# Log decay of an mLSTM attention as one stacked matmul per tile, with gates summed straight into transposed rows

## What was changed

- The high and low parts of a and of the running maximum are stacked on the 128 rows of one operand, four tile pairs q, so that the log decay of a tile is one float32r matmul behind the bf16 mask, in place of four behind one.
- PE sums the gates straight into transposed rows (`to_rows`): 16 matmuls for the input gate, 16 with a triangle for the negative log forget gate. The cumulative sum, its copies and its transposition go.
- The gate bias is a matmul ahead of the gates, and ACT takes the absolute value from PSUM.
- v is centred by a matmul with a projection (`centred_v`), behind the gates on PE, and ACT copies it in place (`place_v`); DVE did this with a reduction and two subtractions.
- ACT writes the constant halves of the operands, takes most of the masked q (`q_diag`), and makes the first two w_hi. Its first `rsqrt_guess` moves ahead of both context copies.
- The first two w_lo move from POOL to DVE: one ahead of `weigh(7)`, the other ahead of `mixed_stats(0, 6)`. wc moves from DVE to POOL.
- Fillers: behind the context transposes 1 in place of 2, behind those of q none in place of 3, behind the gates none in place of 5, one new between the two `to_rows`.

```diff
@@ log_decay, on PE @@
-                pk = pick_r[:, j].rearrange("p b t -> p (b t)")
-                wide_a = lambda t: t[:, NH * j:NH * j + NH, None].to_broadcast([128, NH, S])
-                pe.matmul(o, ident_r[:], wide_a(a_hi), start=True, stop=False)
-                pe.matmul(o, ident_bf[:], later_bf[:, None, :].to_broadcast([128, NH, S]), start=False, stop=False)
-                pe.matmul(o, ident_r[:], wide_a(a_lo), start=False, stop=False)
-                pe.matmul(o, pk, topx_hi[:].rearrange("p h s -> p (h s)"), start=False, stop=False)
-                pe.matmul(o, pk, topx_lo[:].rearrange("p h s -> p (h s)"), start=False, stop=True
+                pe.matmul(o, ident_bf[:], later_bf[:, None, :].to_broadcast([128, NH, S]), start=True, stop=False)
+                if n < 2:
+                    pe.wait_ge(s["a_aside"], 2 * n + 2)
+                if n % 2 == 0:
+                    pe.wait_ge(s["v_topside"], n // 2 + 1)
+                pe.matmul(o, a_side[:, j % 4, j // 4].rearrange("p b t -> p (b t)"),
+                          top_side[:, j % 4].rearrange("p h s -> p (h s)"), start=False, stop=True
                           ).then_inc(s["t_l"], 1)
@@ PE, behind the gates @@
-            pe.matmul(ps[:, 6, 0:64], tri[:], logf[:].rearrange("p j h -> p (j h)"), start=True, stop=True
-                      ).then_inc(s["t_cs"], 1)
-            pe.matmul(ps[:, 0, 0:64], a_blk[:].rearrange("p b c -> p (b c)"), eye2[:], start=True, stop=True
-                      ).then_inc(s["t_at"], 1)
             scores(0)
-            pe.matmul(ps[:, 1, 0:64], c_blk[:].rearrange("p b c -> p (b c)"), eye2[:], start=True, stop=True
-                      ).then_inc(s["t_ct"], 1)
+            centred_v(range(4), 5).then_inc(s["t_v"], 1)
...
+            def to_rows(blk_t, by_time, first, last):
+                for q in range(4):
+                    for r in range(4):
+                        m = pe.matmul(ps[32 * r:32 * r + 32, 6, 64 * q:64 * q + 64],
+                                      blk_t[:, q].rearrange("p a b h -> p (a b h)"), by_time, start=first and q == 0,
+                                      stop=last, skip_group_check=True)
+                return m
+
+            to_rows(ig_blk, eye2[:], True, False)
+            warm(FILL_LN)
+            to_rows(nl_blk, tri2[:], False, True).then_inc(s["t_at"], 1)
...
+            centred_v((4, 5), 7)
             log_decay(0)
+            centred_v((6, 7), 7).then_inc(s["t_v"], 1)
             log_decay(1)
...
@@ ACT, in the loop over the tiles @@
                 decay(n)
-                if n == 0:
+                if n == 1:
+                    place_v(1, 7)
+                if n == 2:
                     act.wait_ge(s["t_em"], 2)
...
+                if n in (2, 3):
+                    q_diag(1, n - 2)
+                if n in (3, 5):
+                    w_high(n // 2 - 1)
@@ DVE, in the loop and behind it @@
-            centre_v(1)
             weigh(0)
+            top_rows(1, 2)
             weigh(1)
-            q_diag(1, 0)
-            q_diag(1, 1)
+            top_rows(2, 2)
+            weigh(2)
+            top_rows(3, 2)
+            weigh(3)
...
             weigh(6)
+            first_w_low(0)
             weigh(7)
...
             norms_out(1, 5)
+            first_w_low(1)
             mixed_stats(0, 6)
```

More of the change, by code:

```diff
@@ L121, in build @@
         mr0 = sb("mr0", [128, NT])
-        vsum = sb("vsum", [128, NT, NH])
-        vmean = sb("vmean", [128, NT, NH])
         v2 = sb("v2", [128, NT, NH, 2, UW])
-        gates = sb("gates", [128, NT, 16])
         absf = sb("absf", [128, NT, NH])
         ef = sb("ef", [128, NT, NH])
+        ig_blk = sb("ig_blk", [128, 4, 2, 2, NH])
+        neg = sb("neg", [128, NT, NH])
         lnf = sb("lnf", [128, NT, NH])
[L129 to L139, removed]
+        nl_blk = sb("nl_blk", [128, 4, 2, 2, NH])
+        a_parts = sb("a_parts", [128, 4, S], F32R)
+        top = sb("top", [128, 4, S])
+        top_parts = sb("top_parts", [128, 4, S], F32R)
         em = sb("em", [128, 4, 2, NH])
@@ L307, in _ @@
                                pattern=[[-1, 128]], channel_multiplier=1).then_inc(s["c_ident"], 1)
-            for t in (tri, e8, head_of_row):
+            for t in (tri2, e8):
                 k.mark(pool.memset(t[:], 1.0))
@@ L315, in _ @@
             pool.tensor_tensor(eye2[:], ident[:, 0:S], ident[:, S:128], ALU.add).then_inc(s["c_small"], 1)
[L317 to L327, removed]
+            pool.tensor_scalar(nid[:], ident[:, 64:96], -1.0, None, ALU.mult).then_inc(s["c_small"], 1)
             k.then(pool.affine_select(out=e8[:], in_=e8[:], compare_op=ALU.is_ge, fill=0.0, base=0,
@@ L335, in _ @@
             pool.tensor_tensor(e2[:], e4[:, 0:2], e4[:, 2:4], ALU.add).then_inc(s["c_small"], 1)
-            pool.affine_select(out=head_of_row[:], in_=head_of_row[:], compare_op=ALU.is_equal, fill=0.0, base=0,
-                               pattern=[[-1, NH], [-NH, 16]], channel_multiplier=1).then_inc(s["c_masks"], 1)
-            pool.wait_ge(s["c_masks"], 1)
+            pool.wait_ge(s["c_small"], 3)
             for b in range(2):
[L342 to L345, removed]
+                rows = slice(64 * b, 64 * b + 64)
+                for n, (t, fill) in enumerate(((tri2, 0.0), (later_bf, NEG))):
+                    pool.affine_select(out=t[rows], in_=t[rows], compare_op=ALU.is_ge, fill=fill, base=0,
+                                       pattern=[[1, S]], channel_multiplier=-1).then_inc(s["c_masks"], 1)
+                    pool.wait_ge(s["c_masks"], 2 * b + n + 1)
+            pool.wait_ge(s["c_zero"], 1)
             for b in range(2):
                 pool.memset(v2[64 * b:64 * b + 64, :, :, b, DH:DH + 1], 1.0).then_inc(s["c_v2zero"], 1)
+            pool.wait_ge(s["c_v2zero"], 2)
+            pool.wait_ge(s["ld_gate"], 64)
+            pool.tensor_tensor(wc[:], wg[:, 1], wg[:, 2], ALU.add).then_inc(s["p_wc"], 1)
             def first_norm(half):
@@ L389, in _ @@
             act.wait_ge(s["c_ident"], 1)
-            act.activation(ident_r[:], ident[:], ACT.Copy).then_inc(s["a_id"], 1)
             act.activation(ident_bf[:], ident[:], ACT.Copy).then_inc(s["a_id"], 1)
+            act.wait_ge(s["v_h8"], 2)
+            act.activation(a_side[64:128].rearrange("p q a b t -> p q (a b) t"),
+                           m4[64:128, None, :, None].to_broadcast([64, 4, 4, S]), ACT.Copy).then_inc(s["c_sides"], 1)
+            for q in range(4):
+                act.activation(top_side[0:64, q], h8[0:64, :, None].to_broadcast([64, NH, S]), ACT.Copy
+                               ).then_inc(s["c_sides"], 1)
             def rsqrt_guess(u, k, n):
@@ L415, in _, with q_diag, place_v @@
                                ACT.Copy).then_inc(s["a_q"], 1)
-            act.wait_ge(s["v_absf"], 1)
+            def q_diag(half, h):
+                act.wait_ge(s["a_q"], 2)
+                act.wait_ge(s["c_small"], 3)
+                for jp in range(2):
+                    j2 = slice(4 * jp + 2 * half, 4 * jp + 2 * half + 2)
+                    act.activation(qd[:, j2, :, h], q_t[:, j2], ACT.Copy, scale=e2[:, h:h + 1]
+                                   ).then_inc(s["a_qd"], 1)
+            def place_v(a, bank):
+                act.wait_ge(s["t_v"], a + 1)
+                act.wait_ge(s["c_v2zero"], 2)
+                for b in range(2):
+                    rows = slice(64 * b, 64 * b + 64)
+                    act.activation(v2[rows, 4 * a:4 * a + 4, :, b, 0:DH],
+                                   ps[rows, bank, :].rearrange("p (j h d) -> p j h d", h=NH, d=DH), ACT.Copy
+                                   ).then_inc(s["a_v2"], 1)
+            q_diag(0, 0)
+            act.wait_ge(s["t_gates"], NT)
+            act.activation(absf[:], ps[:, 4, 0:128].rearrange("p (j g) -> p j g", g=16)[:, :, 0:8], ACT.Abs
+                           ).then_inc(s["a_abs"], 1)
+            act.wait_ge(s["a_abs"], 1)
             act.activation(ef[:], absf[:], ACT.Exp, scale=-1.0).then_inc(s["a_exp"], 1)
@@ L420, in _ @@
             act.activation(lnf[:], ef[:], ACT.Ln, bias=1.0).then_inc(s["a_ln"], 1)
[L421 to L435, removed]
+            place_v(0, 5)
+            act.wait_ge(s["t_at"], 1)
+            act.activation(a_parts[0:64].rearrange("p q t -> p (q t)"), ps[0:64, 6, 0:256], ACT.Copy
+                           ).then_inc(s["a_aparts"], 1)
+            act.wait_ge(s["v_alo"], 1)
+            act.wait_ge(s["v_h8"], 2)
+            for a in range(2):
+                for b in range(2):
+                    act.activation(a_side[0:64, :, a, b], a_parts[0:64].bitcast(F32), ACT.Copy,
+                                   scale=m4[0:64, 2 * a + b:2 * a + b + 1]).then_inc(s["a_aside"], 1)
             def decay(j):
@@ L442, in decay, with w_high @@
                 act.activation(dec[:, j % 2, :], ps[:, j % 2, :], ACT.Exp).then_inc(s["a_dec"], 1)
+            def w_high(slot):
+                act.wait_ge(ld_raw[slot], 32)
```

(179 more changed lines are left out.)

107 lines of the change are left out of this document (37 added, 70 removed).

## What the kernel has to compute

```python
ig = concat(q, k, v) @ igate_kernel + igate_bias
fg = concat(q, k, v) @ fgate_kernel + fgate_bias
cs = cumsum(log_sigmoid(fg))                       # over the 64 times
log_D = where(tril, cs[t] - cs[s] + ig[s], -inf)
m = max(log_D, over s);  D = exp(log_D - m)
C = (q @ k.T / sqrt(16)) * D
h = (C / (max(abs(sum(C)), exp(-m)) + 1e-6)) @ v   # then a layer norm per head, times outnorm_weight
x = x + h
n = layer_norm(x);  x = x + n + (n @ mix_w + mix_b)
n = layer_norm(x);  top-2 router over 8 experts, each silu(n @ w1 + b1) @ w2 + b2, combined and added
```

## The kernel as it stood

| | |
|---|---|
| median of 3 runs | 162.51 us (162.25 to 164.55) |
| profiled execution | 163.01 us |
| its span | 161.3 us |
| PE busy | 148.3 us (92%) |
| DVE busy | 121.6 us (75%) |
| ACT busy | 95.6 us (59%) |
| POOL busy | 32.7 us (20%) |
| granted PE clock | 0.997 of full |
| chain that ended last | PE 56%, DVE 22%, ACT 11%, issue 7% |

### Its profile

One profiled execution on the slowest core, in us unless ns is written; L12 is line 12 of the kernel. 1 busy time (PEld: TensorE's weight loads), 2 busy tenths in 40 slices (PEclk: granted clock), 3 DMA queues, 4 the chain that ended last, 5 costly groups with the idle time before them and its releaser, 6 DMA issues.

```text
span 161.3 us, 2649 instructions
## 1 busy us (share of the span) xinstructions
PE 148.3 (92%) x927; PEld 109.5 (68%) x927; DVE 121.6 (75%) x267; ACT 95.6 (59%) x132; POOL 32.7 (20%) x42
## 2 busy tenths in 40 slices
PE   7978799998999899699999899899899899999970
PEld 2465567777478567478888688688687688688850
DVE  6869779695988768837667957948958957958791
ACT  4063532341464979975777777767768768668600
POOL 3650005502064000000802302303203205000000
PEclk9999999999999999999999999999999999999998
DMA  4994000440000000001998220310400000000006
GB/s 119 235 221 128 2 4 0 134 130 0 2 0 6 0 0 0 0 0 22 415 415 327 69 65 0 94 40 0 113 17 0 0 0 0 0 0 2 0 0 130
DMA packets 11540, 10.84 MB, mean 67 GB/s; under 512 B 1749, under 2 KB 10242, under 8 KB 11274
## 3 DMA queue, kind: packets, MB, share of 16 engines
q1 hardware_dynamic: 10474, 10.19, 21.9%
q10 hardware_dynamic: 1056, 0.52, 1.2%
HBM read 10.15 MB, written 0.56 MB: 66 GB/s over the span
## 4 chain that ended last, share of the span: by engine, by line
PE 56%; DVE 22%; ACT 11%; issue 7%; DVEq 1%; ACTq 0%
DVE h_lo L866 11%; PE ps L1263 6%; PE ps L1265 6%; PE ps L1264 5%; PE ps L1093 5%; PE ps L1005 4%; PE ps L1012 4%; ACT h_hi L518 4%; PE ps L1186 4%; PE ps L1187 4%; PE ps L1188 4%; DVE part_all L918 2%; PE ps L1074 2%; ACT h_f L514 2%; PE ps L1152 2%
## 5 line engine op out<-in xcount | busy, mean ns | idle before, releaser
L866 DVE TENSOR_TENSOR h_lo<-h_f,h_hi 128x1024 fp32r<-128x1024 f32 x30 | 43.4, 1448 | 13.9 <-ACT h_hi L518 13.9
L514 ACT ACTIVATE h_f<-ps,b_now 128x1024 f32<-128x1024 f32 x30 | 33.6, 1121 | 22.7 <-PE ps L1188 17.4
L360 POOL TENSOR_TENSOR w_lo<-raw,w_hi 128x1024 fp32r<-128x1024 f32 x8 | 20.2, 2528 | 86.2 <-DVE w_hi L688 86.2
L518 ACT ACTIVATE h_hi<-ps,b_now 128x1024 fp32r<-128x1024 f32 x30 | 33.3, 1111 | 0.0
L1263 PE MATMUL ps<-h_hi,w_hi 128*128 128x512 f32 x64 | 26.1, 408 | 2.0 <-DVE h_lo L866 2.0
L1186 PE MATMUL ps<-n_hi,w_hi 128*128 128x512 f32 x64 | 25.5, 398 | 1.4 <-ACT h_hi L518 1.4
L1265 PE MATMUL ps<-h_lo,w_hi 128*128 128x512 f32 x64 | 25.3, 396 | 0.0
L1187 PE MATMUL ps<-n_hi,w_lo 128*128 128x512 f32 x64 | 25.2, 394 | 0.0
L1264 PE MATMUL ps<-h_hi,w_lo 128*128 128x512 f32 x64 | 25.2, 393 | 0.0
L1188 PE MATMUL ps<-n_lo,w_hi 128*128 128x512 f32 x64 | 25.0, 390 | 0.0
L1263 PEld LDWEIGHTS ps<-h_hi,w_hi 128*128 128x128 f32 x64 | 12.0, 188 | 6.9 <-DVE h_lo L866 4.1
(11 more groups left out here) (188 smaller groups left out, 194.6 us busy)
## 6 DMA issues: line engine op xcount, KB each, us to landing
raw<-in_L_ffn_w SPq DMA_DIRECT2D x16, 256.0 KB, 3.1
comb_all<-comb_dram SPq DMA_DIRECT2D x1, 3072.0 KB, 12.3
comb_all<-comb_dram SPq DMA_DIRECT2D x1, 1024.0 KB, 5.3
comb_all<-in_ctx ACTq DMA_DIRECT2D x2, 256.0 KB, 5.2
comb_all<-in_x SPq DMA_DIRECT2D x2, 256.0 KB, 4.4
x<-in_x SPq DMA_DIRECT2D x2, 256.0 KB, 5.6
out<-y SPq DMA_DIRECT2D x4, 128.0 KB, 2.5
onw<-n_L_xattn_outnorm_weight SPq DMA_DIRECT2D x1, 64.0 KB, 3.6
```

What stands on the lines that cost most here:

```text
L360: pool.tensor_tensor(w_lo[:, slot, :], raw[:, slot, :], w_hi[:, slot, :].bitcast(F32), ALU.subtract).then_inc(s["p_wlo"], 1)
L514: act.activation(h_f[:, g % 2, :], src, ACT.Silu, bias=bias)
L518: act.activation(h_hi[:, g % 4, :], src, ACT.Silu, bias=bias).then_inc(s["a_hi"], 1)
L866: dve.tensor_tensor(h_lo[:, g % 4, :], h_f[:, g % 2, :], h_hi[:, g % 4, :].bitcast(F32), ALU.subtract).then_inc(s["v_lo"], 1)
```

## A guess before measuring

PE was taken to bound the tile loop, leaning on ACT and DVE after the change. Terms: -2.4 (loop) - 0.9 - 0.7 (ahead) + 1.0 (behind) = -3.0 us, so 159.5 us, range 157.0 to 162.0 us.

## On the chip

Run time went up by 2.4%.

| | before | after |
|---|---|---|
| median | 162.38 us (4 runs, 162.02 to 164.55) | 167.04 us (4 runs, 164.69 to 171.97) |
| profiled execution | 163.01 us | 167.07 us |
| its span | 161.3 us | 165.4 us |
| mean granted PE clock | 0.997 | 0.943 |
| PE / DVE / ACT / POOL busy | 148.3 / 121.6 / 95.6 / 32.7 us | 152.1 / 118.7 / 105.2 / 26.6 us |

The kernel became slower: the ratio is 1.0236, with a 95% interval of 1.0126 to 1.0346, so it is slower, and whether by more than 2% stays open. The ratios in this text leave out executions more than 1.5% above the fastest of the same kernel. The executions of the changed kernel differ by the granted clock: their spans are 163.0, 165.3, 165.4 and 170.2 us at a mean clock of 0.964, 0.942, 0.943 and 0.895. So about 104 us of span go with one whole unit of clock (7.2 us over 0.069).

A forecast was written before the change was run, and what follows sets the result against it.

The forecast's parts named there:

- PE is the bound in the loop, 2.37 us per tile, and the change takes 0.65 us of it away.: Tile loop: PE's chain of 2.37 us per tile falls to 1.7 us; the loop takes 17.2 us, 2.4 us saved.
- the forecast's strongest way to the other side: In the loop ACT's queue stalls every second tile, saving nothing; tail loses 1.5 us; clock falls without fillers; 164 us.
- The new work in the queues of ACT and DVE holds the loop.: Tile loop: ACT gets some 5 us, DVE side rows and a 1.45 us w_lo, so only 2.4 us are saved.
- Ahead of the loop 1.6 us are gained.: Before the first exponential: 0.9 us from inverse root and wc moves, 0.7 us from gates to first exponential.
- The second w_lo on DVE loses 1.0 us behind the loop.: Behind the loop: it takes 1.45 us on DVE ahead of statistics almost on the chain; 1.0 us lost.

The follow-up runs named there:

- dense loop: The changed kernel with three unused 512-column matmuls ahead of each log decay from the third tile on: 164.77 us, ratio to before 1.0143.
- the thinned kernel before: The kernel before, without the change, with three of the five matmuls of each log decay left out: 164.33 us against 162.78, ratio 1.009.

## Review

### Why the prediction was wrong

I forecast 159.5 us (157.0 to 162.0) from 162.5, and the kernel took 167.0 us. The main cause is PE's granted clock. The change takes three of five matmuls of 512 columns out of each tile's log decay, and in the loop that is left the clock falls from 1.00 to 0.50 for 10 us (0.53 on average from 23 to 34 us), then for shorter times at 41 and 54 us. Runs in both directions show it. Three unused 512-column matmuls put into each log decay from the third tile on brought the profiled clock from 0.943 to 0.998 and the span from 165.4 to 161.9 us. With the low parts of the first two experts' weights (w_lo) made on POOL in both, as before, the same unused matmuls brought the ratio to before from 1.0134 (1.0072 to 1.0196) to 1.002 (0.9992 to 1.0047). Three of five left out of the kernel before, with nothing else of the change, dropped its clock to 0.957 and made it slower by 0.9% (0.5% to 1.3%), though PE there also had 1.8 us idle ahead of the fall.

Point by point:

- **PE is the bound in the loop, 2.37 us per tile, and the change takes 0.65 us of it away.** This holds for the work: in the changed kernel a tile at full clock is 1.05 us of values and 0.55 us of log decay. The step that failed is that I multiplied times taken at clock 1.00 into a loop that doesn't get that clock. Where the forecast had 17.2 us for the loop, 2.4 us saved, it took 22.7 us, 3.2 us lost. Of the 5.5 us between the two the first dip costs 4.4 us, an estimate: 11.4 us of chain where full clock needs 7.0.
- **The clock falls for want of fillers, in the forecast's strongest way to the other side.** The clock was named, as the smaller part of a case worth 4% of the chances, and tied to the fillers that the change takes out. With the fillers of before put back the clock was 0.937 and the kernel took 168.3 us. The matmuls that kept the clock up weren't called fillers: they were the log decay itself. The Trainium skill, "TensorE: Matmul & The Clock Gate", Part 1, says that a monitor sets the clock by how busy PE has been, between a half and full rate only. The two levels agree with the 0.50 and 1.00 of these rows; busy in the sense of the profile doesn't explain it, as PE's row shows 11.00 us of 11 in both kernels.
- **The new work in the queues of ACT and DVE holds the loop.** In one place above all: DVE's first w_lo keeps PE waiting for 1.37 us ahead of the last values, 0.42 us before. I priced it at 1.45 us by a subtraction of the same size, and it took 1.97 us beside POOL's x_mid. ACT wasn't the bound: its exponentials still waited for PE, 5.6 us in all, in seven of eight tiles.
- **Ahead of the loop 1.6 us are gained.** Right in kind and too small: the first exponential moved from 20.71 to 18.20 us, 2.5 us.
- **The second w_lo on DVE loses 1.0 us behind the loop.** From the fillers behind the loop to the second half of the router the changed kernel takes 20.66 us, and the one before took 17.63: 3.0 us lost. 1.5 us of them are the 19 fillers, in part at half clock, 5.81 us in place of 4.27. With a dense loop and full clock the same stretch took 18.56 us with the two w_lo on DVE and 17.86 us with them on POOL. So of w_lo's share 0.7 us is shown, and POOL is held up too: its four y beside the second w_lo went from 1.87 to 2.99 us. The third dip, at 54 us, has about 0.6 us: from the first transpose behind the fillers on, the changed kernel takes 13.87 us, and 13.31 us with a dense loop at full clock.

With the loop dense and both w_lo on POOL the changed kernel is level with before, 1.002 (0.9992 to 1.0047), in six of ten executions; the other four had clocks of 0.938 to 0.967 and took 166.69 to 170.22 us. In the profiled one the 2.1 us gained ahead of the loop are spent in it: from 18.60 to 39.89 us it takes 21.3 us, 19.5 before, with 4 us of unused matmuls and 1.8 us for the new m. Whether fewer unused matmuls would hold the clock and leave a gain wasn't tried.

### What to carry to other kernels

Before work is taken out of a stretch of PE, look at what would be left in it: many small matmuls (34 columns of 128 x 64 here) between two long ones may be shown as 100% busy and yet lose half the clock, which here cost more than the work saved. Price such a change at both clocks, from rows of either level, and take the granted clock of the stretch after it as the first thing to read. Work moved off an idle engine needs a look at what it now stands ahead of, and at what runs on the engine with which it contends.

### What the runs showed of the hardware that I had not expected

PE's clock fell in stretches where its row shows no idle time at all: 23 to 34 us, busy 11.00, clock 0.53 in the changed kernel and 0.50 in the thinned kernel before. And how long it stays down differs between executions of one kernel: 0.895 to 0.964 on average for the changed kernel, 170.2 to 163.0 us of span.

DVE and POOL held each other up, in both directions. In the changed kernel the first of POOL's last four y took 1705 ns and the others 443 or so, while DVE worked on the second w_lo, from 51.40 to 52.62 us:

```profile
L340 POOL TENSOR_SCALAR y<-x_mid,r,mr x4: 443/444/1705, 51.1 to 53.6; 128x128 f32<-128x128 f32 x4
```

(The columns are the shortest, the middle and the longest in ns.) With a dense loop and w_lo on POOL it was DVE's multiplication of 128 x 32 that took 1.73 us, 0.18 or 0.19 us elsewhere, till POOL's subtraction of 2.38 us had ended. The Trainium skill, "SBUF — State Buffer", section "Who interferes with whom", says that a DVE instruction with two inputs in SBUF contends with a GpSimd instruction that reads SBUF, and that whoever comes first blocks the other. That the two block each other agrees with these rows. The order agrees in two places: POOL's subtraction had started at 33.75 us, the multiplication at 34.44, and in the changed kernel POOL's x_mid had started at 36.77 us and the first w_lo on DVE, 1.97 us long, at 37.14; the second took 1.22 us. It doesn't in the third: POOL's y is shown from 51.06 us on, 0.34 us ahead of the second w_lo, and was the one that took longer.
